# Storing the bf16 weight copies in other steps, and DMA transposes one step earlier, in a linear-recurrence and feed-forward kernel on eight cores

### Which function is being tuned?

```
x  : (8, 8192, 1024) float32          # a sequence per core
xn = layernorm(x)
# recurrence: Lambda = exp(-exp(nu_log) + 1j*exp(theta_log))
Bu = einsum('ph,blh->blp', (B_re + 1j*B_im) * exp(gamma_log)[:, None], xn)
xs = scan over l of  state = Lambda * state + Bu[l]
s  = real(einsum('hp,blp->blh', C_re + 1j*C_im, xs)) + D * xn
# feed-forward
h  = relu(xn @ W1 + b1)               # 1024 -> 4096
g  = silu(h @ W2 + b2)                # 4096 -> 1024
out = x + s * g
```

### What was edited?

KEEP_STEP names for each of the 24 chunks the step in which its bf16 copy is stored. Before, steps 0 to 5 store 2, 1, 2, 4, 7 and 8 chunks; after, steps 0 to 4 store 0, 2, 4, 7 and 11. So the casts of steps 0 to 5 go from 24, 22, 21, 19, 15 and 8 (109) to 24, 24, 22, 18, 11 and 0 (99), and bf16 loads take the other places. LAST_KEEP becomes 4 and BY_DMA, which is computed from it, 5: the rows of step 5 are no longer transposed by TensorE at the end of step 4 (before: steps 0 to 5 by TensorE, steps 6 to 15 by DMA; after: steps 0 to 4 and 5 to 15).

```diff
-KEEP_STEP = [4, 5, 5, 3, 4, 5, 5, 3, 4, 2, 5, 4, 1, 5, 3, 0, 4, 5, 2, 4, 3, 0, 5, 4]
+KEEP_STEP = [3, 4, 4, 2, 4, 3, 4, 3, 4, 2, 4, 3, 1, 4, 3, 2, 4, 4, 3, 4, 1, 2, 4, 3]
 LAST_KEEP = max(KEEP_STEP)
 
 BY_DMA = LAST_KEEP + 1
```

### What did one profiled run look like?

One profiled execution on the slowest core, in us unless ns is written; L12 is line 12 of the kernel. 1 busy time (PEld: TensorE's weight loads), 2 busy tenths in 40 slices (PEclk: granted clock), 3 DMA queues, 4 the chain that ended last, 5 costly groups with the idle time before them and its releaser, 6 DMA issues.

```text
span 2698.1 us, 34648 instructions; the slowest of 8 cores (2690.6 to 2698.1 us)
## 1 busy us (share of the span) xinstructions
PE 2668.0 (99%) x12480; PEld 1214.6 (45%) x12480; DVE 1902.4 (71%) x2684; ACT 717.1 (27%) x938; POOL 60.0 (2%) x118
## 2 busy tenths in 40 slices
PE   7999999999999999999999999999999999999999
PEld 3444444444444444444444444444444444444444
DVE  7969477594883948849487594865948669395783
ACT  4223222232322322313123131331313213132220
POOL 1000000000000000000000000000000000000000
PEclk9999999999999999999999999999999999999999
DMA  9999999899996996456564554646556555565542
GB/s 173 186 179 192 197 189 198 179 204 207 207 230 180 246 274 202 178 171 217 158 203 172 180 201 150 218 170 196 182 170 208 167 190 185 156 225 171 182 156 94
DMA packets 120743, 508.73 MB, mean 189 GB/s; under 512 B 51072, under 2 KB 51072, under 8 KB 68480
## 3 DMA queue, kind: packets, MB, share of 16 engines
q1 hardware_dynamic: 104304, 391.15, 43.1%
q0 software_dynamic: 16128, 115.35, 26.1%
q10 hardware_dynamic: 144, 0.03, 0.0%
HBM read 551.58 MB, written 58.72 MB: 226 GB/s over the span
## 4 chain that ended last, share of the span: by engine, by line
PE 95%; DMA 4%; DVE 0%; issue 0%; ACT 0%; DVEq 0%; POOLq 0%; ACTq 0%; SPq 0%
PE PS L337 32%; PE PS L350 30%; PE PS L365 16%; PE PS L322 16%; DMA ring<-w 3%; DMA wb<-ring 1%; PE PS L287 0%; DMA xt<-x 0%; DVE st L522 0%; PE PS L301 0%; ACT L416 0%; DVE gmv L525 0%; DVE pq L682 0%; DVE pq L679 0%; DVE lnp L532 0%
## 5 line engine op out<-in xcount | busy, mean ns | idle before, releaser
L337 PE MATMUL PS<-xT,ring 128*128 128x512 bf16 x4096 | 894.5, 379 | 0.0
L350 PE MATMUL PS<-ring,h 128*128 128x512 bf16 x4096 | 886.9, 379 | 1.1 <-DMA ring<-w 1.1
L350 PEld LDWEIGHTS PS<-ring,h 128*128 128x128 bf16 x4096 | 400.6, 98 | 484.8 <-issue 2.1
L337 PEld LDWEIGHTS PS<-xT,ring 128*128 128x128 bf16 x4096 | 400.9, 98 | 483.2
L438 ACT ACTIVATE h<-PS,par_s 128x512 bf16<-128x512 f32 x512 | 351.8, 687 | 501.2 <-PE PS L337 501.2
L322 PE MATMUL PS<-xT,ring 128*128 128x512 bf16 x2032 | 449.0, 379 | 0.0
L679 DVE TENSOR_TENSOR pq<-pq,PS 128x512 f32<-128x512 f32 x96 | 65.9, 686 | 490.6 <-PE PS L365 484.2
L631 DVE TENSOR_TENSOR_SCAN yy<-ab,carry,pq 128x512 f32<-128x512 f32 x256 | 314.0, 1268 | 0.0
L322 PEld LDWEIGHTS PS<-xT,ring 128*128 128x128 bf16 x2032 | 198.9, 98 | 239.6
L445 ACT ACTIVATE gg<-gg 128x512 f32<-128x512 f32 x128 | 76.8, 625 | 680.2 <-DVE gg L671 680.0
L433 ACT ACTIVATE xn<-PS,ab 128x1024 bf16<-128x1024 f32 x128 | 142.6, 1114 | 427.3 <-PE PS L322 421.0
(11 more groups left out here) (78 smaller groups left out, 982.5 us busy)
## 6 DMA issues: line engine op xcount, KB each, us to landing
ring<-wb SPq DMA_DIRECT2D x275, 1024.0 KB, 5.0
ring<-w POOLq DMA_DIRECT2D x108, 1024.0 KB, 21.2
xt<-x SPq DMA_DIRECT2D x64, 512.0 KB, 6.4
out<-xt SPq DMA_DIRECT2D x60, 512.0 KB, 9.6
wb<-ring SPq DMA_DIRECT2D x24, 1024.0 KB, 15.9
out<-xt SPq DMA_DIRECT2D x8, 256.0 KB, 2.0
ring<-w POOLq DMA_DIRECT2D x2, 512.0 KB, 9.0
xT<-xn SPq DMA_TRANSPOSE x40, 5.8
```

The costliest lines, as they stand in the source:

```text
L337: inst = eng.matmul(bk(4 + mi % 4), w[:, o:o + 128], xT[:, kc * N:(kc + 1) * N], start=(kc == 0), stop=(kc == CH - 1))
L350: inst = eng.matmul(bk(i - q + tb), h1[:, o:o + 128], w[:, kl * 512:(kl + 1) * 512], start=(q == 0 and kl == 0), stop=(q == 3 and kl == 7) ...
```

### What were the times without the change?

| | before |
|---|---|
| median of 3 runs | 2882.52 us (2704.59 to 2976.87) |
| the profiled execution's own time | 2699.15 us |
| its span | 2698.1 us (cores: 2690.6 to 2698.1) |
| TensorE matmuls busy | 2668.0 us, 99% |
| VectorE busy | 1902.4 us, 71% |
| ScalarE busy | 717.1 us, 27% |
| casts issued by GpSimd | 110, of 109 chunks (one in two halves); 21.2 us to landing |
| bf16 loads issued by SyncE | 275; 5.0 us to landing |
| bf16 stores | 24; 15.9 us to landing |

### Did it help?

Run time stayed within half a per cent, up by 0.42%.

The changed kernel takes 1.0042 of the time before (95% interval 1.0025 to 1.0060): the median is 2718.37 us, beside 2710.26 us for the kernel before in the runs of the same comparison. (The ratio compares fast executions with fast ones, the medians take in slower ones as well.) Run again on a second chip, it took 1.0026 (1.0012 to 1.0039). So it is slower by some 7 to 11 us, where 2698 us and no difference were forecast. The profiled execution spans 2717.1 us on its slowest core; its cores lie between 2695.0 and 2717.1 us, those of the kernel before between 2690.6 and 2698.1 us. So this pair of executions is 19 us apart, more than the comparison of many runs gives.

The account below looks back on a forecast made before the run. TensorE was taken to set the time, with DMA, full early, counting only where a weight lands late. 2699 - 9 saved + 8 of new waits = 2698 us, between 2684 and 2724; within 2%: 0.91.

Parts of the forecast that it names:

- Where it bounds: Steps 0 to 5: TensorE sets the time; a DMA saving counts only where a weight lands late.
- The saving of 9 us: Early steps: 4.8 us wait in C's second matrix product, about 2 us slow clock, 2 us for step 5's 32 transposes.
- The 8 us of new waits: Steps 1 to 3: added casts and stores make TensorE wait 8 us, slow clock included; six ring slots hide most.
- 10, 10 and 7 us of DMA work: Step 1: two casts, a store, 10 us; step 2: a cast, two stores, 10; step 3: three stores less a cast, 7.
- up to 23: Steps 1 to 3: the added casts and stores ask up to 23 us beyond full DMA.
- The strongest rival: Steps 1 to 3: full DMA delays TensorE all 23 us, plus some 20 us slow clock and held stores: 2733 us; no separate chance.

### Why was the prediction wrong?

**The main cause.** The change is slower because it puts DMA traffic where there was no room left: three more casts (loads of a float32 weight chunk that arrives as bf16) and three more stores of bf16 copies in steps 1 and 2, where the DMA share was 1.02 and 0.99 already. Casts of step 2, which landed in 16.4 us, now land in 28.1 us (means over cores), about as long as the ring of weight slots reaches ahead (27.6 to 34.5 us), and TensorE waits for weights in steps 1 to 3: 0.3 us on a mean core before, 10 us after, in the profiled executions. With the stores of steps 0 to 2 put back alone the kernel took 0.9989 of the time before (0.9977 to 1.0001); as changed it takes 1.0042, and 1.0026 on a second chip. With all stores as changed, but an estimated 6 us of output traffic (1.8 MB at 3.4 us for 1 MB) taken out of each of steps 1 to 3, it took 0.9979 (0.9966 to 0.9993) on that second chip, and no core waited more than 1.9 us for weights.

**Where it bounds: right.** The forecast said that TensorE sets the time, that DMA is full in the early steps and that only a late weight counts. The new time lies in such waits and the slow clock behind them; from step 6 on both traces agree.

**The saving of 9 us: right in kind, smaller in size.** It was 2 us for 32 transposes that TensorE no longer does, 4.8 us for a wait at the end of step 0 behind a store, and 2 us of slow clock. With the output traffic cut, as above, so that nearly no wait is left, the slowest core was 6.1 us faster than before (2699.8 to 2693.7 us) and the mean core 5.7 us, which is about what the change saves. With the early stores put back, the remaining change (DMA transposes a step earlier, ten of the casts gone, fuller steps 3 and 4) shortened the mean core by 2.8 us (2694.7 to 2691.9 us), in line with the 2 us. The waits of step 0 did shrink when its two stores went, but they were not all theirs: 3.6 us a core before, 1.8 after in the first pair of profiles; on other chips 2.3 to 3.2 with the two stores and 0 to 0.4 without.

**The 8 us of new waits: the step that failed.** The forecast added up 10, 10 and 7 us of DMA work for steps 1 to 3, which is 27 us; it wrote up to 23, without saying what comes off, and let the ring hide all but 8. That steps 1 to 3 ask for more than they move is borne out, since taking 6 us out of each removed the waits; the size of the excess was not measured. The 8 us is the term that was mis-sized: against the kernel with the output traffic cut, on the same chip, the mean core lost 8.3 us (2688.9 to 2697.2) and the slowest 13.8 us (2693.7 to 2707.5; means over the runs compared). The 8 us would do for a mean core, by luck rather than by a reckoning, for the forecast gives none; the kernel's time is the slowest core's. With 6.1 us saved, 13.8 us lost leaves the 7.7 us by which the slowest core is later than before (2699.8 to 2707.5); the mean core lost 2.6 us (2694.6 to 2697.2). One sentence of the forecast led there: that 170 us of DMA had been hidden in a step of 167 us was taken for room. It was a sign that the room was used up: casts landed in 27.4 us in step 1 and were back at 16.4 us in step 2 only as long as step 2 asked for no more; three added casts, or three added stores, made it 23.5 or 24.1 us. Against the 27.6 us that the ring allows the chunks of C, the tightest, a cast in step 2 of the kernel before had some 11 us to spare; after, it had none.

**The strongest rival** was just this, full DMA delaying TensorE by all 23 us, at 2733 us with 20 us of clock and holds on top. It had the mechanism and overstated the price. That the slowest core of the profiled execution waited 23.2 us is chance: 6.6 us of it was for a bf16 load behind the DMA transposes and 2.2 us fell in step 0, which leaves some 14 us in steps 1 to 3.

**The other rivals.** That the DMA transposes do it, because they stop SyncE for up to 38.4 us in a full step: the kernel with the transposes alone put back took 1.0037 (1.0024 to 1.0051), about as much. They can make the slowest core of a single execution (6.6 us in one, 14.6 us in another kernel), but are not the main cause. That held ring slots do it by themselves fell too: with less output traffic GpSimd still stood behind stores for 178.4 us, and TensorE waited 1.9 us at most. That they have a part did not fall. Some waits of the changed kernel lie behind a store of 25 to 28 us and a slow cast, others behind a slow cast alone (41.77 us).

**What stays open.** How the loss divides between casts that land late and slots that are held: with stores that hold nothing the waits on casts fell to 1.7 us a core, but waits on bf16 loads came in their place and the kernel took 1.0053 (1.0034 to 1.0072); and three extra stores made TensorE wait 4.7 us a core in step 3, three extra casts 1.2 us, though casts of step 2 landed alike. With only the early stores put off, and three stores in step 3 instead of seven, the kernel took 1.0007 (0.9981 to 1.0033), so the loss probably needs the packed stores that follow as well; how much each adds was not tried. Whether the full engines or the memory behind them set the limit cannot be told from here. The Trainium skill (HBM Reference, section Specifications (TRN2)) states about 358 GB/s for a core when both cores of a pair stream. By the chunk sizes, an estimate of what step 2 reads from and writes to that memory is 53.5 MB in 168 us before, 318 GB/s, and 56.6 MB after, 337 GB/s, so near to that figure; no run here shows which limit it is.

### What carries over to other kernels?

A DMA share of 1 does not tell how much more a stage can take: steps 1 and 2 of the old kernel both showed it, with casts landing in 27 and 16 us. Read the time from issue to landing and set it against how far ahead the buffers let a load be issued; when the two meet, as they did here at about 28 us, further transfers turn into waits. And when several cores share a limit, size new waits for the slowest core, not the mean: here new waits and their slow clock cost the mean core 8.3 us and the slowest 13.8 us.

### What did the hardware show that was not expected?

Three or four microseconds decide a core: in one execution of the same program, cores whose casts landed in 24.0 and 24.6 us never waited and took 2686.5 and 2686.3 us, while one at 28.3 us took 2709.9 us.

A DMA transpose issued behind much other traffic keeps SyncE, and every load behind it: four took 38.42 us in step 4 of the changed kernel's slowest core and 42.47 us in another run, against 9.11 us one step later. The DMA share while they ran does not tell these apart (1.17 and 0.96 on that core), but the share in the 10 us ahead of them does: on the eight cores of the changed kernel it was 0.97 to 1.03 ahead of four that took 21.3 to 38.42 us, and 0.29 to 0.34 one step later, ahead of four that took 8.1 to 9.4 us. In the kernel before, at the end of step 5, it was 0.44 to 0.77 and they took 15.6 to 31.2 us, and no core waited for it.
